# Value matmuls one step later, rounded halves on ScalarE and normalized rows on VectorE in a fused two-layer decoder

### What is the reference?

```python
x = x + _L0_attn_ref(_layernorm(x), ...)              # stage A0
x = x + _L0_xattn_ref(_layernorm(x), ctx, ctx, ...)   # A1
x = x + _L0_ffn_ref(_layernorm(x), ...)               # M0
x = x + _L1_attn_ref(_layernorm(x), ...)              # A2
x = x + _L1_xattn_ref(_layernorm(x), ctx, ...)        # A3
x = x + _L1_ffn_ref(_layernorm(x), ...)               # M1

# _L1_attn_ref, 16 heads of 8 features
q, k = _apply_rope(q), _apply_rope(k)          # t * cos + rot * sin
scores = einsum('bhtd,bhsd->bhts', q, k) * scale
scores = where(causal[None, None], -inf, scores)
attn = softmax(scores)
out = einsum('bhts,bhsd->bhtd', attn, v)
return out.transpose(0, 2, 1, 3).reshape(B, T, D) @ Wo.T
```

### What was edited?

Value matmuls move from offset LS + 2 to LS + 3, and with them all that follows; `probs` gets buffers for four steps, the V projection moves one step. In the rotary stage alone ScalarE writes the upper halves of q and k, and VectorE normalizes the rows, one sequence at a time, with one operation in place of GpSimd's two over four sequences.

```diff
-T_AT, Q_AT, K_AT, V_AT = 10, 11, 12, 15
+T_AT, Q_AT, K_AT, V_AT = 10, 11, 12, 16
-        probs = sb("probs", [P, 4, 512])
+        probs = sb("probs", [P, 8, 512])
@@ GpSimd
-                                both = probs[:, 2 * (off % 2) + u, :].rearrange("p (g t) -> p g t", g=4)
+                                both = probs[:, 2 * (off % 4) + u, :].rearrange("p (g t) -> p g t", g=4)
...
+                            if not rope:
                                 pool.wait_ge(rstd_done, q + 1)
...
                                 nc.gpsimd.tensor_tensor(h[:], c.x[:, bass.ds(GB * q, GB), :], wide(mean_var[:, par, :, 0]),
                                                         ALU.subtract).then_inc(centered, 1)
                                 pool.wait_ge(centered, q + 1)
                                 nc.gpsimd.tensor_tensor(h[:], h[:], wide(rstd[:, par, :]), ALU.mult).then_inc(h_done, 1)
...
+                                if not rope:
                                     nc.gpsimd.tensor_copy(cut[:, 0, :], whole[:, 0:n_col]).then_inc(hi, 1)
...
-                        off = k - LS - 4
+                        off = k - LS - 5
                         if biased and off % 2 == 0 and valid(b := place(i, off, 2), B):
...
-                        off = k - LS - 6
+                        off = k - LS - 7
@@ ScalarE
-                                if u == 0 and (not isinstance(n, int) or n >= 2):
-                                    act.wait_ge(pv_made, n - 1)
-                                nc.scalar.activation(probs[0:nk, 2 * (off % 2) + u, :], ps_st[0:nk, u, :], ACT.Exp,
+                                if u == 0 and (not isinstance(n, int) or n >= 4):
+                                    act.wait_ge(pv_made, n - 3)
+                                nc.scalar.activation(probs[0:nk, 2 * (off % 4) + u, :], ps_st[0:nk, u, :], ACT.Exp,
                                                      scale=scale).then_inc(exp_done, 1)
...
-                        off = k - LS - 5
+                        off = k - LS - 6
                         if off % 2 == 0 and valid(b := place(i, off, 2), B):
                             take_proj(act, act_eng, b, (off // 2) % 2)
...
+                        for at, whole, done, cut, hi, stored in (
+                            (Q_AT + 1, q_all, q_done, q_cut, q_cut_hi, q_stored),
+                            (K_AT + 1, k_all, k_done, k_cut, k_cut_hi, k_stored),
+                        ):
+                            off = k - at
+                            if rope and off % 8 == 0 and valid(q := place(i, off, 8), NG):
+                                act.wait_ge(done, q + 1)
+                                if not isinstance(q, int) or q >= 1:
+                                    act.wait_ge(stored, 64 * q)
+                                nc.scalar.activation(cut[:, 0, :], whole[:], ACT.Copy).then_inc(hi, 1)
@@ VectorE
-                        off = k - LS - 4
+                        off = k - LS - 5
                         b = place(i, off, 2)
...
+                        off = k - RSTD_AT - 1
+                        if rope and off % 8 == 0 and valid(q := place(i, off, 8), NG):
+                            par = (off // 8) % 2
+                            dve.wait_ge(rstd_done, q + 1)
+                            if not isinstance(q, int) or q >= 1:
+                                dve.wait_ge(hT_made, q)
+                            for r in range(GB):
+                                ins = nc.vector.tensor_scalar(h[:, r, :], blk(c.x, GB * q + r), mean_var[:, par, r, 0:1],
+                                                              rstd[:, par, r:r + 1], ALU.subtract, ALU.mult)
+                            ins.then_inc(h_done, 1)
@@ TensorE
-                        off = k - LS - 5
+                        off = k - LS - 6
                         if off % 2 == 0 and valid(b := place(i, off, 2), B):
                             pe.wait_ge(outT_done, b + 1)
...
-                        off = k - LS - 2
+                        off = k - LS - 3
                         if valid(n := place(i, off, 1), NP):
...
-                                             probs[0:nk, 2 * t + u, g * P:(g + 1) * P].rearrange("p (b t) -> p b t", t=32),
+                                             probs[0:nk, 2 * (off % 4) + u, g * P:(g + 1) * P].rearrange("p (b t) -> p b t", t=32),
```

More of the change, by code:

```diff
@@ L93, in attention @@
     cols = GB * nk
-    n_bodies = -(-(NP + LS + 7) // BODY)
+    n_bodies = -(-(NP + LS + 8) // BODY)
     with ExitStack() as stack:
@@ L307, in body @@
                             nc.gpsimd.tensor_tensor(rstd[:, par], var_eps[:, par], c.minus_half[:], ALU.pow).then_inc(rstd_done, 1)
[L308 to L316, removed]
+                            if not rope:
+                                pool.wait_ge(rstd_done, q + 1)
+                                wide = lambda ap: ap.rearrange("p (r d) -> p r d", d=1).to_broadcast([P, GB, D])
+                                if not isinstance(q, int) or q >= 1:
+                                    pool.wait_ge(hT_made, q)
+                                nc.gpsimd.tensor_tensor(h[:], c.x[:, bass.ds(GB * q, GB), :], wide(mean_var[:, par, :, 0]),
+                                                        ALU.subtract).then_inc(centered, 1)
+                                pool.wait_ge(centered, q + 1)
+                                nc.gpsimd.tensor_tensor(h[:], h[:], wide(rstd[:, par, :]), ALU.mult).then_inc(h_done, 1)
                         for at, roped, part, whole, done, cut, hi, lo, stored, n_col in (
@@ L331, in body @@
                                 pool.sem_inc(cut_from, 1)
-                                nc.gpsimd.tensor_copy(cut[:, 0, :], whole[:, 0:n_col]).then_inc(hi, 1)
+                                if not rope:
+                                    nc.gpsimd.tensor_copy(cut[:, 0, :], whole[:, 0:n_col]).then_inc(hi, 1)
                                 pool.wait_ge(hi, q + 1)
                                 nc.gpsimd.tensor_tensor(cut[:, 1, :], whole[:, 0:n_col], cut[:, 0, :], ALU.subtract).then_inc(lo, 1)
-                        off = k - LS - 4
+                        off = k - LS - 5
                         if biased and off % 2 == 0 and valid(b := place(i, off, 2), B):
```

### What did one profiled run look like?

The page is one execution under the profiler, slowest core; times in us unless marked ns, Lnnn a source line. Parts: engine busy times, 40 slices in busy tenths (PEclk is TensorE's granted clock), DMA queues, the critical chain, the costliest instruction groups (busy, mean ns, idle before and its releaser), DMA issues. The chain is left out here.

```text
span 2447.1 us, 73739 instructions
## 1 busy us (share of the span) xinstructions
PE 1890.6 (77%) x26676; PEld 1284.3 (52%) x26676; DVE 1636.2 (67%) x4308; ACT 1073.6 (44%) x2119; POOL 1275.1 (52%) x1517
## 2 busy tenths in 40 slices
PE   5888969999779558776773789899848988885543
PEld 3666647777667435444442455455525665564532
DVE  4888847777767667555452577677737887875752
ACT  3666636666434225444441343334415665662121
POOL 4555535555226248888885677777733333321133
PEclk8999979999769669888886899999968998996556
DMA  5323323333211024433334322221213222223224
GB/s 168 122 103 115 127 82 99 106 104 103 74 39 42 27 68 79 80 67 68 66 54 88 104 71 71 84 86 69 70 48 93 69 87 64 75 71 105 56 69 104
DMA packets 207871, 200.38 MB, mean 82 GB/s; under 512 B 38331, under 2 KB 179771, under 8 KB 207675
## 3 DMA queue, kind: packets, MB, share of 16 engines
q1 hardware_dynamic: 182395, 178.62, 23.6%
q0 software_dynamic: 25344, 20.01, 5.7%
HBM read 110.83 MB, written 91.92 MB: 83 GB/s over the span
## 5 line engine op out<-in xcount | busy, mean ns | idle before, releaser
L366 ACT ACTIVATE A_probs<-A_ps_st 128x512 f32<-128x512 f32 (+1 forms) x1024 | 553.2, 591 | 564.5 <-PE A_ps_st L552 564.5
L425 DVE TENSOR_REDUCE A_row_max<-A_ps_s 128x4 bf16<-128x512 f32 (+1 forms) x1024 | 555.8, 564 | 177.3 <-PE A_ps_s L525 131.7
L630 PE MATMUL A_ps_o<-A_probs,A_v_ones 128*32 128x128 f32 (+1 forms) x8192 | 345.2, 285 | 31.3 <-POOL A_probs L300 29.5
L552 PE MATMUL A_ps_st<-minus_identb,A_row_max 128*128 128x128 bf16 (+1 forms) x4096 | 337.8, 228 | 0.0
L552 PEld LDWEIGHTS A_ps_st<-minus_identb,A_row_max 128*128 128x128 bf16 (+1 forms) x4096 | 251.1, 110 | 50.9 <-issue 5.4
L1446 POOL DMA_INDIRECT acc<-M_experts_res,M_index x144 | 228.5, 1587 | 79.4 <-issue 42.6
L630 PEld LDWEIGHTS A_ps_o<-A_probs,A_v_ones 128*32 128x32 f32 (+1 forms) x8192 | 195.4, 111 | 130.3 <-POOL A_probs L300 35.8
L1431 POOL DMA_INDIRECT M_experts_rows<-table,M_index x144 | 168.3, 1169 | 160.6 <-issue 152.8
L544 PE MATMUL A_ps_st<-A_q_parts,A_k_parts 32*128 32x128 f16 (+1 forms) x4096 | 215.0, 225 | 42.4 <-DVE A_ps_st L167 22.6
L525 PE MATMUL A_ps_s<-A_k_parts,A_q_parts 32*128 32x128 f16 (+1 forms) x4096 | 187.3, 212 | 36.9 <-DVE A_row_max L425 31.1
L525 PEld LDWEIGHTS A_ps_s<-A_k_parts,A_q_parts 32*128 32x128 f16 x4096 | 107.8, 95 | 194.3 <-issue 119.2
(11 more groups left out here) (221 smaller groups left out, 4051.5 us busy)
## 6 DMA issues: line engine op xcount, KB each, us to landing
spread_q<-A_q_cut SPq DMA_DIRECT2D x256, 128.0 KB, 1.8
A_q_parts<-spread_q SPq DMA_DIRECT2D x64, 512.0 KB, 4.1
spread_k<-A_k_cut SPq DMA_DIRECT2D x128, 128.0 KB, 1.8
A_k_parts<-spread_k SPq DMA_DIRECT2D x32, 512.0 KB, 4.6
spread_k<-A_k_cut SPq DMA_DIRECT2D x128, 77.0 KB, 2.3
A_k_parts<-spread_k SPq DMA_DIRECT2D x32, 308.0 KB, 4.0
table<-M_h SPq DMA_DIRECT2D x32, 256.0 KB, 2.4
A_cT<-in_ctxT SPq DMA_DIRECT2D x32, 154.0 KB, 2.9
```

What stands on the lines that cost most here:

```text
L366: nc.scalar.activation(probs[0:nk, 2 * (off % 2) + u, :], ps_st[0:nk, u, :], ACT.Exp, scale=scale).then_inc(exp_done, 1)
L425: nc.vector.tensor_reduce(row_max[:, 2 * (off % 2) + u, :], ps_s[:, u, 0:4 * nk].rearrange("p (g k) -> p g k", g=4), AX.X, ALU.max).then_i ...
L552: ins = mm(ps_st[0:nk, u, g * P:(g + 1) * P], row_max[:, jj + u, g:g + 1].to_broadcast([P, nk]), c.minus_identb[:], start=False, stop=g == ...
L630: ins = mm(into[:, :, t, :], v_ones[0:nk, par, H * r + 4 * (2 * t + u) + g, from_:from_ + VW], probs[0:nk, 2 * t + u, g * P:(g + 1) * P].r ...
```

### What were the times without the change?

| what | value |
|---|---|
| median of 3 runs | 2452.28 us (2443.05 to 2462.63) |
| the profiled execution's own time, its span | 2448.92 us, 2447.1 us |
| busy, whole span: PE, DVE, ACT, POOL | 1890.6, 1636.2, 1073.6, 1275.1 us |
| A2, 1468 to 1530 us (62 us): PE, DVE, ACT, POOL busy | 56.15, 45.47, 23.40, 46.79 us |
| the same stretch, granted clock | 0.94 |
| A0, 122 to 183 us (61 us): PE, DVE, ACT, POOL busy | 54.52, 53.19, 39.12, 30.70 us |
| A1, 428 to 489 us (61 us): PE, DVE, ACT, POOL busy | 59.09, 47.28, 38.70, 32.83 us |
| A2's causal selects, first and last start | 1371.1 and 1785.0 us |

### What happened to the run time?

The kernel now needs 2.6% less time.

The changed kernel took 2386.88 us (median of 6 runs, 2382.22 to 2390.10) against 2451.07 us (median of 6, 2438.10 to 2462.63) of the kernel before: a ratio of 0.9739, 95% interval 0.9716 to 0.9762, 64 us less.

A forecast was written before the change was run, and what follows sets the result against it. TensorE was taken as the limiter in the rotary causal stage, the only one to gain. Select wait 29.5 us plus clock 12 less 8 us gave about 34 us off 2452: 2418 us, range 2388 to 2450 us.

The forecast's parts named there:

- The failed step: Attention stages other than the rotary causal one: hardly any wait at the value matmuls, so their times stay unchanged.
- The wait for the selects: Rotary causal stage: value matmuls wait 29.5 us for GpSimd's causal select of the exponentials; nearly all should go.
- the clock's term: Rotary causal stage: mean granted clock of 0.94 may rise to 0.97, worth 3% of 414 us, 12 us.
- the forecast's own rate: Rotary causal stage: a clock rise from 0.94 to 0.97 counted as 3% of 414 us.
- the burst of 1.72 us once in eight steps: Rotary causal stage: TensorE stands 1.72 us when GpSimd does normalization and halves of q and k between selects.
- The two moves: Rotary causal stage: normalization and rounding taken off GpSimd, some 3.3 us of about 21 per group of eight steps.
- The longer ends: Four attention stages: one more step at each end, with more waits for row maxima, together costs about 8 us.
- The other side: Rotary add and power delay ScalarE and VectorE 3 us in each of 16 groups: 48 us back, 2466 us; slower 0.07.

### Why was the prediction wrong?

**The failed step: "the other three stages have hardly any wait at the value matmuls and stay".** The forecast looked for gain only where value matmuls wait for their inputs, which is in the rotary causal stage A2. That premise holds: in the last attention stage, A3, they waited 0.0 us in 300 us. But the change also moved all output work and the V projection by one step against the normalization and the cuts of q and k. In A3 that is worth 30.8 us, nearly the 31 us by which the kernel beat the forecast of 2418 us. With only the scores, and all that hangs on them, and the V projection moved by one step, so that the output work falls on its new steps but the value matmuls get no slack, A3 was 32.4 us shorter and the kernel took 2401 us.

In A3 VectorE's multiplication of the outputs (two SBUF inputs, 128x128) had met GpSimd's normalization: 640 ns on average and up to 1.17 us, for 0.28 us alone. The bias copy behind it, which VectorE makes for the next transposed scores, was late. After each of eleven such meetings in 300 us TensorE stood for 1.13 to 1.29 us, and the granted clock of that stretch was 0.93. After the change the multiplication takes 334 ns, the longest wait for a bias copy is 0.67 us, and the clock is 1.00. With GpSimd's two normalization operations left out in A3 of the kernel before, A3 was 24.9 us shorter and the clock 0.99, which makes the meeting the cause of most of it. The Trainium skill says, in "GPSIMD Engine Reference", section "Key points", that GpSimd shares its SBUF interfaces with VectorE and contends with VectorE instructions that have two SBUF inputs or run in a two-port mode; the 1.16 us for 0.28 us agree.

The rows for this were in the trace before: the same multiplication of 128x128 took 0.27 us at its shortest and 1.27 us at its longest, TensorE waited 20.6 us in 300 us of A3 for VectorE's bias copies, and a granted clock of 0.86 to 0.93 in a stage whose TensorE is 90% busy should have been asked about.

**The wait for the selects: the right wait, the clock's term too small, and only part of its cause.** The forecast took 29.5 us for the wait and 12 us for the clock, less 8 us. With the later timetable and neither move A2 is 47.2 us shorter: inside the stage the wait went to 0.0 us and the clock from 0.94 to 1.00, double the rise that was counted. At the forecast's own rate that rise is worth 25 us in place of 12 (an estimate, 6% of 414 us). Not all of the 47.2 us is slack: the run that moved the scores without slack shortened A2 by 8.8 us, so some 38 us are left for the slack. The forecast put the burst of 1.72 us once in eight steps down to the normalization and the halves of q and k together. It stands behind the rotary add and the halves of k alone. With both moves and no slack it is still 1.70 us, as GpSimd waits 0.74 us for ScalarE's rounding where it had rounded for 0.61 us itself.

**The two moves: forecast as part of the relief, they bring nothing.** Without the later value matmuls they left the time as it was (ratio 0.9991 to 1.0033), though GpSimd's busy time in A2 fell by a sixth (234.4 to 194.9 us in 310 us). The forecast had GpSimd's work at about 21 us a group; the 234.4 us in 310 us make 19.6 us of a group's 25.9 us, which changes nothing in its sum. With the later value matmuls the moves cost 10.7 us of A2: 438.4 us for 427.7. The normalization operations took 0.41 us each on VectorE, not the 0.26 us of the forecast, and TensorE waited 4.0 us for them; with the rounding on ScalarE, GpSimd waited 33 us for ScalarE and ScalarE 18 us for GpSimd in 280 us, and 5.2 us of the value matmuls' wait came back. With the rounding back on GpSimd and only the rows on VectorE that wait was 0.0 us and A2 took 434.1 us; how the rest of the cost splits is not settled. In A2 two errors nearly cancelled, by luck: 34 us were forecast, 47.2 us were to be had, the moves took 10.7 us of them, and 36.5 us came.

**The longer ends: not shown.** The forecast counted waits for the row maxima and one more step at the end of each of four stages at 8 us in all. A0 and A1 together are 4.4 us longer, though 2% more matmuls are done in 90 to 280 us (3623 for 3548) and in 400 to 600 us (3995 for 3920). At the start of A1, 370 to 400 us, the clock is 0.81 for 1.00. But the run that moved the scores without slack has a pipeline as long as the changed kernel's, and its A0 and A1 are 8.3 us shorter than before. So the 4.4 us are not the price of one more step by itself. Where they come from was not tried.

**The other side.** The strongest way to a slower kernel was that ScalarE and VectorE, now in order behind GpSimd's rotary add and power, hold up the exponentials and row maxima by 3 us a group, 48 us in all. The moves do cost, but 10.7 us in A2.

The main causes, for the 61.2 us between the two traces (64 us between the medians): in A2 the later timetable gives 47.2 us, mostly by ending the value matmuls' wait for the selects and the fall of the clock behind it, and the moves take 10.7 us of that back. In A3 the new placement of output work and V projection gives 30.8 us. Some 6 us are lost in the other stages. With the value matmuls two steps later than before, so that the output work is back on its old steps and often meets the normalization again, A3 was still 20.3 us shorter than before, at a clock of 1.00. The long stalls were gone there too: the V projection of 1.05 us, one step later than before, now keeps TensorE busy while VectorE is held up, and TensorE waits 0.23 us where it waited 1.29 us. That this move is what ends them is read from the timeline; it was not run alone.

### What carries over to other kernels?

When a pipeline offset changes, everything behind it moves against everything else: list per step what each engine does before and after, and look for short operations whose longest duration is several times their shortest. Here a wait that came in bursts was cured by one step of slack, and not by taking a sixth of the work off the engine that was waited for, as that work did not stand in the step of the burst or came back as a wait for the engine that had taken it over. Where the granted clock of a busy stage is below 1.00, find the stall in front of each fall. Removing it can give back more than its own length: with the normalization left out in A3, TensorE's waits for bias copies fell by some 8 us over the stage (an estimate from 30.1 us for 49 sequences and 25.9 us for 53, of 64), and the stage was 24.9 us shorter.

### What did the runs show of the hardware?

A VectorE operation with two SBUF inputs that meets a wide GpSimd operation did not merely slow down: it ended about 0.15 us behind the end of the GpSimd operation, though it takes 0.28 us by itself. In 300 us of A3 before, from 1880 us on, eleven multiplications met the first normalization operation and eleven the lower half of q. GpSimd's operation had started first each time, and each multiplication ended 0.14 to 0.16 us after it. In one, GpSimd's operation runs from 1994.18 us for 1.04 us and ends at 1995.22 us, and the multiplication, from 1994.20 us for 1.16 us, ends at 1995.36. In another, against the lower half of q:

```profile
2007.93 1.16 POOL L334 TENSOR_TENSOR A_q_cut<-A_q_all,A_q_cut 128x512 f16<-128x512 f32 x1
...
2008.41 0.83 DVE L434 TENSOR_TENSOR A_normed<-A_turned,A_recip 128x128 f32<-128x128 f32 x1
```

Ends at 2009.09 and 2009.24 us. The GpSimd operation keeps its time (1.04 us met or not), and VectorE's bias copy into PSUM, with one SBUF input, takes 0.66 to 0.69 us beside GpSimd's normalization as elsewhere.
